# One interleaved beginning in place of three stages in a row

### What does this kernel compute?

```python
def _srms(x):
    rms = jnp.linalg.norm(x, axis=-1, keepdims=True) * x.shape[-1] ** (-0.5)
    return x / (rms + EPS)
...
u = jax.nn.silu(x @ u_w + u_b)                  # x: layer-normalised, (16, 512, 256)
v = jax.nn.silu(x @ v_w + v_b)                  # 768 channels
pos_idx = jnp.arange(n, dtype=x.dtype)[:, None]
h_ = pos_idx @ pos_w + pos_b                    # position network, (512, 128)
for w, bb in ((lw0, lb0), (lw1, lb1), (lw2, lb2)):
    h_ = jax.nn.relu(_srms(h_)) @ w + bb
coefs = jax.nn.relu(_srms(h_)) @ out_w + out_b  # (512, 768)
...
pos = pos * decay                               # decay: 0.99 ** position
...                                             # causal convolution of v with the coefficients, over positions
out = u * out
return out @ o_w + o_b
```

### Which lines change?

The function of the position network is gone, and its operations are in the Toeplitz unit. A loop written out over 20 steps orders the work of each engine. In step `at` VectorE takes the statistics of sequence `at`, normalises sequence `at` - 1 and adds the bias to the values of sequence `at` - 4; a part of the position network stands between the first two in steps 1 to 14. TensorE, ScalarE and GpSimd have matching orders. The sequences come through a ring of four instead of two, in the space of the coefficient tiles. The network's tiles lie in the second group's value tile. Its coefficients go from PSUM to the padded rows in one operation of VectorE instead of one of ScalarE and one of VectorE. The first four tiles of coefficients are loaded once all sequences are turned and the store of the coefficients has landed. The copies that complete the first tiles (`widen`, `fill`) stand behind the first group's activations instead of ahead of them.

```diff
 SHIFT = P - PQ
-def position_coefficients(nc, c, pad_dram):
+def toeplitz_unit(nc, c, x_dram, pad_dram, conv_dram, gated_dram):
...
-        x = sb("t_x", [P, 2, NT, E])
-        xn = T[:, :, :, :].rearrange("p r a f -> p (r a f)")[:, 0:2 * NT * E]\
-            .rearrange("p (r i e) -> p r i e", r=2, e=E)
...
+        T_flat = T[:, :, :, :].rearrange("p r a f -> p (r a f)")
+        x, xn = (T_flat[:, k * 4 * NT * E:(k + 1) * 4 * NT * E].rearrange("p (r i e) -> p r i e", r=4, e=E)
+                 for k in range(2))
+        later = V[1][:, :, :].rearrange("p c j -> p (c j)")
+        taken = [0]
+        def part(size):
+            taken[0] += size
+            return later[:, taken[0] - size:taken[0]]
+        padded = part(NCG * ROW).rearrange("p (g r) -> p g r", r=ROW)
+        p_h, square, active = (part(NT * R).rearrange("p (i n) -> p i n", n=R) for _ in range(3))
+        activeT = part(L)
+        p_decay = part(L)
+        out_w = part(D1)
+        layer_w, layer_b = (part(3 * R).rearrange("p (k n) -> p k n", n=R) for _ in range(2))
+        first_w, first_b = part(R), part(R)
...
+        turn_bank = conv_bank
+        pT, p_out = u_bank[0], (u_bank[0], u_bank[1])
+        pH = u_bank[1][:, :].rearrange("p (i n) -> p i n", n=R)
...
+            def load_x(b):
+                sp.dma_start(x[:, b % 4, :, :], x_v[b, :, :, :]).then_inc(x_in[b % 4], 16)
+            p_consts = [(positions[:, :], c["positions"]), (first_w, c["pos_w"].partition_broadcast(P)),
+                        (first_b, c["pos_b"].partition_broadcast(P)), (layer_w, c["layer_w"]),
+                        (layer_b, c["layer_b"].partition_broadcast(P)), (out_w, c["out_w"]), (out_b[:, :], c["out_b"]),
+                        (p_decay, c["decay"].partition_broadcast(P))]
+            for b in range(2):
+                load_x(b)
+            for dst, src in p_consts:
+                sp.dma_start(dst, src).then_inc(p_loaded, 16)
+            for b in range(2, 4):
+                load_x(b)
             load_weights(0, 0)
...
+            for b in range(4, B):
+                sp.wait_ge(xn_done, (b - 3) * NT + 1)
+                load_x(b)
+            sp.wait_ge(decayed, NCG)
+            sp.dma_start(pad_dram.rearrange("(g p) r -> p g r", p=P), padded).then_inc(p_stored, 16)
             sp.wait_ge(xnT_done, B + 1)
+            sp.wait_ge(p_stored, 16)
             for n in range(RING_T):
                 load_tiles(0, n)
...
+            nc.gpsimd.memset(padded, 0.0).then_inc(zeroed, 1)
+            for b in range(B):
+                r = b % 4
+                pool.wait_ge(var_done, (b + 1) * NT)
+                if b >= 4:
+                    pool.wait_ge(xn_done, (b - 3) * NT + 1)
+                nc.gpsimd.tensor_scalar(shifted[:, r, :], moments[:, r, :, 1], LN_EPS, None, ALU.add)\
+                    .then_inc(eps_added, 1)
+                pool.wait_ge(eps_added, b + 1)
+                nc.gpsimd.tensor_tensor(rstd[:, r, :], shifted[:, r, :], half[:, :], ALU.pow).then_inc(rstd_done, 1)
...
+            def statistics(b):
+                r = b % 4
+                dve.wait_ge(x_in[r], 16 * (b // 4 + 1))
+                for i in range(NT):
+                    nc.vector.bn_stats(stats[:, r, i, :], x[:, r, i, :]).then_inc(stat_done, 1)
+                dve.wait_ge(stat_done, (b + 1) * NT)
+                if b >= 4:
+                    dve.wait_ge(xn_done, (b - 3) * NT + 1)
+                for i in range(NT):
+                    nc.vector.bn_aggr(moments[:, r, i, :], stats[:, r, i, :]).then_inc(var_done, 1)
+            def normalise(b):
+                r = b % 4
+                dve.wait_ge(rstd_done, b + 1)
+                dve.wait_ge(var_done, (b + 1) * NT)
+                if b >= 4:
+                    dve.wait_ge(xnT_done, b - 2)
+                for i in range(NT):
+                    nc.vector.tensor_scalar(xn[:, r, i, :], x[:, r, i, :], moments[:, r, i, 0:1], rstd[:, r, i:i + 1],
+                                            ALU.subtract, ALU.mult).then_inc(xn_done, 1)
+            def first_rows():
+                dve.wait_ge(p_loaded, 16 * 8)
+                for i in range(NT):
+                    nc.vector.scalar_tensor_tensor(p_h[:, i, :], first_w, positions[:, i:i + 1], first_b,
+                                                   ALU.mult, ALU.add).then_inc(h_ready, 1)
+            def squares(layer):
+                dve.wait_ge(h_ready, NT + layer)
+                nc.vector.tensor_tensor(square, p_h, p_h, ALU.mult).then_inc(squared, 1)
+                dve.wait_ge(squared, layer + 1)
+                nc.vector.tensor_reduce(norm[:, :], square, AX.X, ALU.add).then_inc(summed, 1)
+            def activate_rows(layer):
+                dve.wait_ge(rooted, layer + 1)
+                nc.vector.tensor_scalar(rms[:, :], rms[:, :], float(R) ** -0.5, SRMS_EPS, ALU.mult, ALU.add)\
+                    .then_inc(p_step, 1)
+                dve.wait_ge(p_step, 2 * layer + 1)
+                nc.vector.reciprocal(inverse[:, :], rms[:, :]).then_inc(p_step, 1)
+                dve.wait_ge(p_step, 2 * layer + 2)
+                for i in range(NT):
+                    nc.vector.tensor_scalar(active[:, i, :], p_h[:, i, :], inverse[:, i:i + 1], 0.0, ALU.mult, ALU.max)\
+                        .then_inc(active_ready, 1)
+            def next_rows(layer):
+                dve.wait_ge(layer_done, layer + 1)
+                dve.wait_ge(active_ready, NT * (layer + 1))
+                bias = layer_b[:, layer:layer + 1, :].to_broadcast([P, NT, R])
+                nc.vector.tensor_tensor(p_h, pH, bias, ALU.add).then_inc(h_ready, 1)
+            def decayed_rows(g):
+                if g == 0:
+                    dve.wait_ge(zeroed, 1)
+                dve.wait_ge(coef_done, g + 1)
+                nc.vector.scalar_tensor_tensor(padded[:, g, PAD:PAD + L], p_out[g % 2][:, :], out_b[:, g:g + 1], p_decay,
+                                               ALU.add, ALU.mult).then_inc(decayed, 1)
...
+            dve.wait_ge(w_in[0], 32)
+            for at in range(B + 4):
+                if at < B:
+                    statistics(at)
+                if at == 1:
+                    first_rows()
+                    squares(0)
+                if at in (2, 4, 6, 8):
+                    activate_rows(at // 2 - 1)
+                if at in (3, 5, 7):
+                    next_rows((at - 3) // 2)
+                    squares((at - 1) // 2)
+                if 9 <= at < 9 + NCG:
+                    decayed_rows(at - 9)
+                if 1 <= at <= B:
+                    normalise(at - 1)
+                if at >= 4:
+                    add_bias(0, 0, at - 4)
             widen(0, 1)
             fill(0, 0)
-            dve.wait_ge(w_in[0], 32)
-            for b in range(B):
-                add_bias(0, 0, b)
...
+            def copy_turned(b):
+                act.wait_ge(xnT_done, b + 2)
+                for k in range(KE):
+                    nc.scalar.copy(xnT[:, k, b * L:(b + 1) * L], turn_bank[b % 2 * 2 + k][:, :]).then_inc(xnT_out, 1)
+            def root(layer):
+                act.wait_ge(summed, layer + 1)
+                nc.scalar.activation(rms[:, :], norm[:, :], ACT.Sqrt).then_inc(rooted, 1)
+            def copy_active(layer):
+                act.wait_ge(turned, layer + 1)
+                nc.scalar.copy(activeT, pT[:, :]).then_inc(turned_out, 1)
...
+            for at in range(B + 4):
+                if at in (1, 3, 5, 7):
+                    root((at - 1) // 2)
+                if at in (2, 4, 6, 8):
+                    copy_active(at // 2 - 1)
+                if 1 <= at <= B:
+                    copy_turned(at - 1)
+                if at >= 4:
+                    activate(0, 0, at - 4)
             widen(0, 0)
             fill(0, 1)
-            for b in range(B):
-                activate(0, 0, b)
...
+            def turn_x(b):
+                pe.wait_ge(xn_done, (b + 1) * NT + 1)
+                if b >= 2:
+                    pe.wait_ge(xnT_out, KE * (b - 1) + 1)
+                for k in range(KE):
+                    for i in range(NT):
+                        last = nc.tensor.transpose(turn_bank[b % 2 * 2 + k][:, i * P:(i + 1) * P],
+                                                   xn[:, b % 4, i, k * P:(k + 1) * P], ident[:, :])
+                last.then_inc(xnT_done, 1)
+            def turn_active(layer):
+                pe.wait_ge(active_ready, NT * (layer + 1))
+                for i in range(NT):
+                    last = nc.tensor.transpose(pT[:, i * P:(i + 1) * P], active[:, i, :], ident[:, :])
+                last.then_inc(turned, 1)
+            def layer_rows(layer):
+                pe.wait_ge(turned_out, layer + 1)
+                for i in range(NT):
+                    last = nc.tensor.matmul(pH[:, i, :], activeT[:, i * P:(i + 1) * P], layer_w[:, layer, :],
+                                            start=True, stop=True)
+                last.then_inc(layer_done, 1)
```

(130 more changed lines are left out.)

### What does the profiler show before the change?

The page is one execution under the profiler, slowest core; times in us unless marked ns, Lnnn a source line. Parts: engine busy times, 40 slices in busy tenths (PEclk is TensorE's granted clock), DMA queues, the critical chain, the costliest instruction groups (busy, mean ns, idle before and its releaser), DMA issues. The chain is left out here.

```text
span 4770.8 us, 67380 instructions
## 1 busy us (share of the span) xinstructions
PE 3934.5 (82%) x21236; PEld 2722.7 (57%) x21236; DVE 3169.0 (66%) x5066; ACT 2565.3 (54%) x3413; POOL 2128.3 (45%) x1344
## 2 busy tenths in 40 slices
PE   3899999968788888888888888888888866569998
PEld 2776667534455554555555555545555544458887
DVE  4444444422788889888898888898887889711111
ACT  1677677613556556565566565565665644223222
POOL 1000000000455564654655645646546457468886
PEclk7999999978888888988888888899888866689999
DMA  2355556761211221221221112212211111068886
GB/s 87 99 154 169 161 169 178 221 191 45 65 56 56 65 62 54 65 67 50 61 65 58 56 52 69 63 54 65 66 50 58 41 45 42 29 176 223 217 226 165
DMA packets 320473, 464.32 MB, mean 97 GB/s; under 512 B 32521, under 2 KB 200714, under 8 KB 309754
## 3 DMA queue, kind: packets, MB, share of 16 engines
q1 hardware_dynamic: 278458, 340.21, 24.1%
q0 software_dynamic: 41664, 119.73, 9.4%
HBM read 364.39 MB, written 106.73 MB: 99 GB/s over the span
## 5 line engine op out<-in xcount | busy, mean ns | idle before, releaser
L1101 POOL TENSOR_TENSOR m_dBx<-dtx,m_B 128x1024 f32<-128x1024 f32 x512 | 1206.3, 2360 | 1225.4 <-DVE m_h L1363 1224.8
L1576 ACT ACTIVATE bank<-m_dt,A 128x512 f32<-128x512 f32 x1024 | 695.8, 689 | 1018.3 <-DVE m_h L1363 1016.3
L1363 DVE TENSOR_TENSOR_SCAN m_h<-bank,m_dBx 128x512 f32<-128x512 f32 x1024 | 1193.4, 1208 | 63.5 <-ACT bank L1576 40.8
L1811 PE MATMUL bank<-ident,m_h 128*128 128x128 f32 x4096 | 679.9, 317 | 267.3 <-DVE m_acc L1376 248.0
L1811 PEld LDWEIGHTS bank<-ident,m_h 128*128 128x128 f32 x4096 | 551.7, 163 | 510.6 <-DVE m_h L1363 177.3
L1376 DVE SCALAR_TENSOR_TENSOR m_acc<-bank,m_CT,m_acc 128x512 f32<-128x512 f32 x960 | 668.6, 739 | 225.1 <-PE bank L1811 223.0
L1705 PE MATMUL bank<-f_xT,gu_w 128*128 128x512 f32 x1280 | 640.5, 648 | 3.7 <-issue 2.0
L1705 PEld LDWEIGHTS bank<-f_xT,gu_w 128*128 128x128 f32 x1280 | 261.0, 215 | 281.0 <-issue 267.6
L595 PE MATMUL t_bank<-t_T,t_V 128*16 128x128 f32 (+3 forms) x6144 | 396.5, 279 | 0.0
L1055 POOL MEMSET half<- 128x4 f32 x1 | 0.1, 101 | 836.0 <-issue 836.0
L595 PEld LDWEIGHTS t_bank<-t_T,t_V 128*16 128x16 f32 (+3 forms) x6144 | 313.1, 118 | 82.9 <-issue 78.2
(11 more groups left out here) (221 smaller groups left out, 5948.3 us busy)
## 6 DMA issues: line engine op xcount, KB each, us to landing
m_B<-b_rows SPq DMA_DIRECT2D x256, 256.0 KB, 3.3
t_T<-pad_coefficients SPq DMA_DIRECT2D x192, 304.0 KB, 3.6
gu_w<-in_gu_w SPq DMA_DIRECT2D x160, 256.0 KB, 3.8
convolved<-t_result SPq DMA_DIRECT2D x96, 256.0 KB, 2.4
t_conv<-convolved SPq DMA_DIRECT2D x96, 256.0 KB, 3.8
gated<-t_gated SPq DMA_DIRECT2D x96, 256.0 KB, 3.6
f_h<-gated SPq DMA_DIRECT2D x16, 1536.0 KB, 9.5
out<-f_x SPq DMA_DIRECT2D x32, 512.0 KB, 4.2
```

The lines of the kernel that those rows point to most:

```text
L1101: nc.gpsimd.tensor_tensor(m_dBx[:, part, :], dtx[:, part, :], m_B[:, n % 2, :].unsqueeze(1).to_broadcast([P, HALF, L]), ALU.mult)\
L1363: nc.vector.tensor_tensor_scan(m_h[n % 2][:, j, :], decay_bank[k % RING_A][:, :], m_dBx[:, j, :], 0.0, ALU.mult, ALU.add).then_inc(scanned, 1)
L1576: nc.scalar.activation(decay_bank[k % RING_A][:, :], m_dt[r][:, j, :], ACT.Exp, scale=A[:, j, n:n + 1])\
L1811: last = nc.tensor.transpose(ph.psum("h", n, i)[:, j * P:(j + 1) * P], m_h[n % 2][:, j, i * P:(i + 1) * P], ident[:, :])
```

### What were the times without the change?

| what | before |
|---|---|
| time, median of 3 runs | 4774.01 us (4772.47 to 4775.48) |
| profiled execution | 4772.76 us |
| its span in the trace | 4770.8 us |
| mean granted clock of TensorE, share of full speed | 0.881 |
| TensorE busy (PE) | 3934.5 us, 82% |
| VectorE busy (DVE) | 3169.0 us, 66% |
| ScalarE busy (ACT) | 2565.3 us, 54% |
| GpSimd busy (POOL) | 2128.3 us, 45% |

### What happened to the run time?

The edit saved 0.98% of the run time.

The changed kernel took 4729.14 us (median of 4 runs, 4727.06 to 4733.38), the kernel before 4774.74 us (4 runs beside it). The ratio is 0.9902, 95% interval 0.9887 to 0.9918: 45.6 us faster. The profiled execution has a span of 4725.3 us and a mean granted clock of 0.886 (before: 4770.8 us and 0.881).

A forecast was written before the change was run, and what follows sets the result against it. A chain of waits, no engine full, bounds the stretch before the first convolution: 18 + 67 + 18 + 21 + 7 + 4 = 135 us, near 137 with the lower clock, 37 us earlier than before. Predicted: 4737 us, range 4722 to 4753.

The forecast's parts named there:

- network and values move into gaps: Ahead of the first convolution: position network and values move into gaps of the normalisation, with no arithmetic removed.
- The forecast of these waits, 21 us: In the loop: VectorE waits behind transposes and values, three steps for a layer (3 us each), six for coefficients (2 each).
- start at 18 us: Kernel start: four sequences and the weights go in front, about 3.5 MB, so VectorE starts at an estimated 18 us.
- VectorE's work in the loop: In the loop: 67 us for 16 sequences at about 4.2 us each, plus 17.8 us for the network.
- The 3.3 us for the normalisation of a sequence: In each loop step: one sequence costs VectorE 3.3 us (6.67 per pair), before 0.69 us for the value bias.
- 0.2 us of small waits: In each loop step: small waits bring 3.3 us plus 0.69 us for the value bias to about 4.2 us.
- The last sequence's way to the first convolution: Behind the loop: transposes, copies, values and activation add 7 us, widening and filling the first tiles 4 us.
- the 2 us set aside for the lower clock: Ahead of the first convolution: values at TensorE's lower clock may add 2 or 3 us to the 135 us sum.
- the gain reaches the end whole: Behind the first convolution: everything keeps its order, so the 37 us gained there should reach the end whole.

### Why was the prediction right, and where its sum was off?

The forecast was 4737 us, between 4722 and 4753; measured were 4729.14 us, 45.6 us faster than before.

**The main cause.** The beginning of the kernel was a chain of waits, and VectorE's largest in the normalisation was for the loads of the sequences. In the kernel before, its statistics waited 33.1 us for them, 13.7 us ahead of the first sequence and 19.4 us inside the normalisation; with four buffers instead of two they wait once, 16.9 us at the very start, and not again. The first convolution moved from 173.82 to 124.03 us, by 49.8 us. With the changed kernel's three stages put back in a row, it was at 138.23 us: 35.6 us of the gain need no interleaving, 27.5 us of them in the normalisation (77.44 to 49.91 us), 8.0 us by the store of the coefficients, the block boundary and the first load leaving the path. Interleaving gave the other 14.2 us. With the ring cut to two and all interleaving kept, the first convolution was at 151.68 us and the time 4754.74 us, so 25.6 of the 45.6 us were lost again.

**The forecast that network and values move into gaps: half right.** With only the values interleaved the kernel took 4727.40 us, against 4729.14 with both: no difference clear of noise. The network's products stood behind the values in TensorE's order, and VectorE waited for them 18.8 us inside the loop, as against 17.9 us with the network by itself. Issued ahead of the values, they cost 1.7 us of waits, and the kernel took 4706.90 us. Order was not the only reason: with the values taken out of the loop and the network left in, nothing stood between transposes and products, and VectorE still waited 15.4 us for them, with TensorE's granted clock at 0.70 over that loop. The forecast of these waits, 21 us, met the measured 21.1 by luck: it was 9 us for the layers (measured 4.8), 12 for the coefficients (14.0) and nothing for the values (2.3). It also took them as a price of interleaving, which they are not: one change in TensorE's order, which brought the upper clock with it, takes nearly all of them away.

**The load ring was not a term of the forecast at all.** It counted a step at VectorE's own work, which is what four buffers allow, and so had the effect in the sum without naming it. The waits on loads, the largest in the profile of the old normalisation, should have stood first. The time fell in the range without the text having named what gave most of the gain.

**The sum, term by term.** VectorE was forecast to start at 18 us and started at 16.86. The mis-sized term was VectorE's work in the loop: 67 us for the sequences and 18 for the network, 85 together, were forecast, 72.66 measured. The 3.3 us for the normalisation of a sequence came from one 10 us window that held 26 of VectorE's instructions where two sequences have 24; over the whole stage it is 49.63 us for 16 sequences, 3.10 each. Of the 0.2 us of small waits forecast for each step, some 1 us in all was there, and four of the 16 biases, 2.8 us, fall behind the loop. Most of the rest is that VectorE's operations follow each other more densely in the new order: with the stages in a row, its normalisation kept it busy 47.55 us for the work that took 49.63 before. The last sequence's way to the first convolution was forecast at 7 + 4 us and took 12.33, and the 2 us set aside for the lower clock were not needed on top. So the first convolution came at 124 instead of 137 us.

**That the gain reaches the end whole: nearly.** 49.8 us at the first convolution became 45.5 us between the two spans of the profiled executions. From the first bank of results to the second it is 8.81 us against 6.27 before (124.03 to 132.84, and 173.82 to 180.09). TensorE now stands for 5.44 us ahead of the first convolution, as the first tiles are completed behind the last activations, and the 64 products that follow take 6.39 us, against 4.06 before. The changed kernel and its five variants all show this, 7.8 to 9.2 us. Whether it lasts to the end is not shown: from the first convolution to the end it is 4597.0 us in the kernel before and 4596.2 to 4601.3 in those six, and four executions of the changed kernel differ by 6.3 us among themselves.

TensorE's clock bears on the waits: over the loop of the changed kernel the granted clock was 0.86 (levels of 1.2 and 2.4 GHz, mixed), with the transposes of a sequence in 1.04 us at the upper level and 1.97 us at the lower; with the products ahead of the values it was 0.98. A step with a coefficient took 7.50 us with TensorE partly at the lower level and 5.87 us at the upper, and 4.25 us at the upper with the products in front. The Trainium skill, page "TensorE: Matmul & The Clock Gate", section "HAM oscillation — how this bites in real kernels", shows a kernel whose matrix engine stops again and again between short runs of products, and so does much of them at the lower clock. The traces agree, with a granted clock of 0.52 in the normalisation of the kernel whose stages stand in a row, where TensorE stops after each sequence and is busy 30.69 of 49.91 us.

The Trainium skill, page "Trainium Kernel Development and Optimization", section "Best Practices", advises double-buffering so that transfers overlap with compute. Two buffers were there before, and 19.4 us of waits inside the normalisation with them; with four there were none. Three were not tried.

### What carries over to other kernels?

Before stages are woven together, count the waits inside each: here a ring of two in place of four took away more than half of the gain, and to let a load run several steps ahead needs only buffers. When work is woven into an engine's program, put what another engine waits for next ahead of what is needed later; the same interleaving was worth 45.6 us with the urgent products behind and 67.2 us with them in front, part of it by the upper clock that came with this order. Take an engine's work for a step from a whole stage divided by its steps, not from one window.

### What did the runs show of the hardware?

In the kernel with a ring of two, a load of 512 KB that was issued when its buffer came free was used 3.6 us later (82.53 to 86.14 us), and VectorE stood for 3.04 us of it. That is as long as a whole step without a part of the network (3.60 us, 104.63 to 108.23, with only the values inside). It fits with a ring of two, one step ahead, having waited longer (48.7 us behind the first load) than the old order in pairs (19.4 us).

The four sequences, the network's constants and the weights that now stand in front moved at 210 GB/s over the first 16.86 us, with the transfer engines busy 69% of the time.

The lower clock is paid where another engine waits. In a step with VectorE waiting for a coefficient, the two products took 1.91 us at the lower level in place of 1.02, and the eight transposes ahead of them 1.97 in place of 1.10.

Interleaving made ScalarE change between the square root and the values' activation: its profile has six loads of a table (ACT_TABLE_LOAD), 1.28 us each, up to 180 us in the changed kernel, and two with the stages in a row. VectorE never stood waiting for a root in the loop.
